# Four parts for the first expert's rows, adapter rows gathered behind the last row gather, products of ones ahead of expert 0

### What does this kernel compute?

```python
# mixture of experts: 8 experts, top 2 per token, cap = 512 rows each
disp = jnp.zeros((E, cap, D)).at[e_flat, p_flat].add(x_rep * kmask[:, None])
h = jax.nn.gelu(jnp.einsum('ecd,edh->ech', disp, w1) + b1[:, None, :], approximate=False)
y = jnp.einsum('ech,ehd->ecd', h, w2) + b2[:, None, :]
out = (y[e_flat, p_flat] * w[:, None]).reshape(N, K, D).sum(axis=1)
# adapters: 8 picked out of 32, each 128 x 128
out = jnp.einsum('k,kod,bsd->bso', weights, W[ids], x) + jnp.einsum('k,ko->o', weights, b[ids])
```

### What was edited?

The gathers of expert 0 each get a semaphore of their own, and its rows are turned, copied and multiplied in four blocks of 128 instead of two of 256, with banks 0 and 5 in turn. The counts of the semaphores for turned and copied rows grow by two throughout. Five bf16 products of ones, 512 columns each, stand ahead of the first turn in TensorE's order; nothing reads what they write. The eight adapter row gathers move behind the last gather of expert 7, and the sum over adapter rows moves from expert 6's place in VectorE's order to expert 7's, ahead of that expert's bias.

```diff
+BRIDGE = 5
-HALF = CAP // 2
...
-        s_xr_first = [sem(f"s_xr_first{i}") for i in range(2)]
+        s_xr_first = [sem(f"s_xr_first{i}") for i in range(SC)]
...
                 if e > 1:
-                    pool.wait_ge(s_xrT, e)
+                    pool.wait_ge(s_xrT, e + SC - 2)
                 for c in range(SC):
                     pool.indirect_dma_start(out=xr_g[:, e % 2, c, :], out_offset=None, in_=xbuf,
                                             in_offset=bass.IndirectOffsetOnAxis(
                                                 ap=row_of[:, e * SC + c:e * SC + c + 1], axis=0)
-                                            ).then_inc(s_xr_first[c // 2] if e == 0 else s_xr_in[e % 2], 16)
+                                            ).then_inc(s_xr_first[c] if e == 0 else s_xr_in[e % 2], 16)
...
-                if 2 <= e < 6:
-                    for i in range(2 * (e - 2), 2 * (e - 2) + 2):
-                        pool.indirect_dma_start(out=a_rows[:, i, :], out_offset=None,
-                                                in_=WA.rearrange("a o d -> (a o) d"),
-                                                in_offset=bass.IndirectOffsetOnAxis(ap=a_idx[:, i:i + 1], axis=0)
-                                                ).then_inc(s_ag, 16)
-
+
+            for i in range(PICKS):
+                pool.indirect_dma_start(out=a_rows[:, i, :], out_offset=None, in_=WA.rearrange("a o d -> (a o) d"),
+                                        in_offset=bass.IndirectOffsetOnAxis(ap=a_idx[:, i:i + 1], axis=0)
+                                        ).then_inc(s_ag, 16)
...
-            for i in range(2):
+            for i in range(SC):
                 act.wait_ge(s_xrT, i + 1)
-                act.activation(xrT_g[:, i * HALF:(i + 1) * HALF], bank[5 * i][:, 0:HALF], ACT.Copy
+                act.activation(xrT_g[:, i * P:(i + 1) * P], bank[5 * (i % 2)][:, 0:P], ACT.Copy
                                ).then_inc(s_xrT_ev, 1)
...
-            def first_half_turned(i):
-                pe.wait_ge(s_xr_first[i], 16 * SC // 2)
-                for c in range(SC // 2):
-                    last = pe.transpose(bank[5 * i][:, c * P:(c + 1) * P], xr_g[:, 0, i * SC // 2 + c, :], ident)
-                last.then_inc(s_xrT, 1)
-
-            def first_half_layer(i):
+            def first_turned(i):
+                pe.wait_ge(s_xr_first[i], 16)
+                if i > 1:
+                    pe.wait_ge(s_xrT_ev, i - 1)
+                pe.transpose(bank[5 * (i % 2)][:, 0:P], xr_g[:, 0, i, :], ident).then_inc(s_xrT, 1)
+
+            def first_layer(i):
                 pe.wait_ge(s_xrT_ev, i + 1)
                 for c in range(HC):
-                    last = pe.matmul(bank[1 + c][:, i * HALF:(i + 1) * HALF], w1_g[:, c * P:(c + 1) * P],
-                                     xrT_g[:, i * HALF:(i + 1) * HALF], start=True, stop=True)
-                    if i == 1:
+                    last = pe.matmul(bank[1 + c][:, i * P:(i + 1) * P], w1_g[:, c * P:(c + 1) * P],
+                                     xrT_g[:, i * P:(i + 1) * P], start=True, stop=True)
+                    if i == SC - 1:
                         last.then_inc(s_f1, 1)
...
             pe.wait_ge(s_kv_act, 4)
-            first_half_turned(0)
+            for i in range(BRIDGE):
+                pe.matmul(bank[0][:, :].rearrange("p (a b) -> p a b", b=P), ones16[:],
+                          ones16[:].unsqueeze(1).to_broadcast([P, 4, P]), start=True, stop=True)
+            first_turned(0)
             pe.wait_ge(s_kv_act, 5)
             pe.wait_ge(s_kv_dve, 3)
             pe.wait_ge(s_w1c, 1)
-            first_half_layer(0)
-            first_half_turned(1)
-            first_half_layer(1)
+            first_layer(0)
+            for i in range(1, SC):
+                first_turned(i)
+                first_layer(i)
...
-                if e == 6:
+                if e == 7:
                     v.wait_ge(s_ag, 16 * PICKS)
```

More of the change, by code:

```diff
@@ L733, in evict_rows @@
             def evict_rows(e):
-                act.wait_ge(s_xrT, e + 2)
+                act.wait_ge(s_xrT, e + SC)
                 act.wait_ge(s_f1, HC * e)
@@ L1037, in turn_rows @@
                 pe.wait_ge(s_xr_in[half], 16 * SC * nth)
-                pe.wait_ge(s_xrT_ev, e + 1)
+                pe.wait_ge(s_xrT_ev, e + SC - 1)
                 for c in range(SC):
@@ L1058, in expert @@
                 if not first:
-                    pe.wait_ge(s_xrT_ev, e + 2)
+                    pe.wait_ge(s_xrT_ev, e + SC)
                     pe.wait_ge(s_w1c, e + 1)
```

### What does the profiler show before the change?

The page is one execution under the profiler, slowest core; times in us unless marked ns, Lnnn a source line. Parts: engine busy times, 40 slices in busy tenths (PEclk is TensorE's granted clock), DMA queues, the critical chain, the costliest instruction groups (busy, mean ns, idle before and its releaser), DMA issues.

```text
span 231.9 us, 4094 instructions
## 1 busy us (share of the span) xinstructions
PE 181.3 (78%) x1128; PEld 142.7 (62%) x1128; DVE 140.4 (61%) x604; ACT 113.6 (49%) x313; POOL 126.3 (54%) x140
## 2 busy tenths in 40 slices
PE   7885999999788876899798798995045777777970
PEld 2674999998686765678367377664033544544750
DVE  4684588889887894178445515441035566779771
ACT  2469788786434695433532523543013444445730
POOL 5232005555566467778778778000678888885230
PEclk9999799999999998899999999999555799999999
DMA  6949992000000001112331322111121111221011
GB/s 209 294 92 342 301 294 89 23 23 25 17 30 27 25 0 48 46 45 79 90 93 38 98 76 60 57 45 47 34 57 45 45 43 36 71 59 45 23 48 45
DMA packets 19768, 18.35 MB, mean 79 GB/s; under 512 B 2544, under 2 KB 16166, under 8 KB 19622
## 3 DMA queue, kind: packets, MB, share of 16 engines
q1 hardware_dynamic: 17370, 13.40, 19.3%
q0 software_dynamic: 2368, 4.73, 7.6%
q10 hardware_dynamic: 12, 0.00, 0.0%
HBM read 13.93 MB, written 4.19 MB: 78 GB/s over the span
## 4 chain that ended last, share of the span: by engine, by line
POOL 45%; issue 20%; PE 16%; DVE 8%; DMA 4%; ACT 4%; DVEq 2%; SPq 0%; POOLq 0%; ACTq 0%
POOL xr_g L552 12%; POOL y_all L575 12%; POOL xh_g L534 6%; POOL a_rows L564 5%; PE bank L1073 5%; POOL rstd L582 3%; PE bank L1063 3%; PE bank L843 3%; POOL h_g L542 2%; POOL rstd L528 2%; DMA expert_rows_in<-xh_g 2%; POOL x_all L523 2%; PE bank L924 1%; DMA xr_g<-expert_rows_in,row_of 1%; DMA expert_rows_out<-y_g 1%
## 5 line engine op out<-in xcount | busy, mean ns | idle before, releaser
L575 POOL DMA_INDIRECT y_all<-expert_rows_out,from_slot x32 | 30.8, 962 | 27.0 <-DMA expert_rows_out<-y_g 18.3
L552 POOL DMA_INDIRECT xr_g<-expert_rows_in,row_of x32 | 34.6, 1082 | 11.6 <-issue 9.1
L743 ACT ACTIVATE h_g<-bank,cols 128x512 f32<-128x512 f32 x32 | 21.7, 687 | 30.9 <-PE bank L1063 30.1
L1073 PE MATMUL bank<-w_all,h_g 128*128 (+1 forms) x256 | 29.9, 275 | 0.0
L1073 PEld LDWEIGHTS bank<-w_all,h_g 128*128 128x128 f32 x256 | 29.3, 192 | 0.5 <-issue 0.5
L1063 PE MATMUL bank<-xrT_g,w_g 128*128 128x512 f32 x56 | 25.2, 592 | 0.0
L528 POOL TENSOR_TENSOR rstd<-ve,cst 128x2 f32<-128x2 f32 x8 | 5.7, 716 | 29.8 <-DVE ve L1344 29.8
L1510 DVE SCALAR_TENSOR_TENSOR x_all<-y_all,gate,x_all 128x128 f32<-128x128 f32 x32 | 10.2, 348 | 15.9 <-DMA y_all<-expert_rows_out,from_slot 15.3
L582 POOL TENSOR_TENSOR rstd<-ve,cst 128x2 f32<-128x2 f32 (+2 forms) x13 | 12.8, 986 | 9.9 <-DVE ve L1564 7.0
L1424 DVE COPY w_g<-w_all 128x512 f32<-128x512 f32 x8 | 3.8, 480 | 22.5 <-PE bank L1063 15.2
L1063 PEld LDWEIGHTS bank<-xrT_g,w_g 128*128 128x128 f32 x56 | 10.1, 190 | 10.0 <-issue 9.8
(11 more groups left out here) (254 smaller groups left out, 510.5 us busy)
## 6 DMA issues: line engine op xcount, KB each, us to landing
w_all<-in_L_ffn_w SPq DMA_DIRECT2D x1, 2048.0 KB, 9.4
expert_rows_out<-y_g SPq DMA_DIRECT2D x8, 256.0 KB, 2.3
mask_i<-in_mask_Bx1xS_ik SPq DMA_DIRECT2D x1, 1024.0 KB, 7.2
expert_rows_in<-xh_g SPq DMA_DIRECT2D x8, 128.0 KB, 1.8
out<-fin_g SPq DMA_DIRECT2D x8, 128.0 KB, 1.8
ctx_all<-in_ctx SPq DMA_DIRECT2D x1, 768.0 KB, 7.7
cst<-in_constants SPq DMA_DIRECT2D x1, 640.0 KB, 4.7
x_all<-in_x SPq DMA_DIRECT2D x2, 256.0 KB, 3.6
```

What stands on the lines that cost most here:

```text
L552: pool.indirect_dma_start(out=xr_g[:, e % 2, c, :], out_offset=None, in_=xbuf, in_offset=bass.IndirectOffsetOnAxis(ap=row_of[:, e * SC + c ...
L575: pool.indirect_dma_start(out=y_all[:, t, k, :], out_offset=None, in_=ybuf, in_offset=bass.IndirectOffsetOnAxis(ap=from_slot[:, k, t:t + 1 ...
L743: act.activation(h_g[:, c, :], bank[1 + c][:, :], ACT.Gelu, bias=cols36[:, bass.ds(HC * e + c, 1)]).then_inc(s_gelu, 1)
L1073: last = pe.matmul(bank[6][:, s * D:(s + 1) * D], h_g[:, c, s * P:(s + 1) * P], w2_all[:, bass.ds(e, 1), c, :].rearrange("p a d -> p (a d) ...
```

### How long did it take before?

| | us |
|---|---|
| time, median of 3 runs (lowest, highest) | 232.75 (232.43, 233.05) |
| the profiled execution's own time | 234.04 |
| its span, first to last instruction | 231.9 |
| busy: TensorE / VectorE / ScalarE / GpSimd | 181.3 / 140.4 / 113.6 / 126.3 |
| GpSimd gathers of expert rows (L552), busy | 34.6 |
| GpSimd gathers of adapter rows (L564), busy | 11.3 |
| GpSimd gathers of results (L575), busy | 30.8 |
| TensorE second layers (L1073) / first layers of experts 1 to 7 (L1063), busy | 29.9 / 25.2 |

### What happened to the run time?

Change in run time: -2.5%.

The kernel after the change took 227.16 us (median of 4 runs, 226.86 to 227.75), beside 232.9 us for the kernel before in the same comparison: a ratio of 0.975, 95% interval 0.971 to 0.979. The profiled execution of after took 227.75 us and has a span of 225.6 us.

What follows compares the result with a forecast made beforehand. GpSimd's issuing was taken to bound the kernel between experts 1 and 6, with TensorE the limit afterwards. Four steps at 7.50 instead of 8.89 us save 5.6: 232.75 - 5.6 gives 227.2 us, range 226.2 to 229.2.

Steps and rivals of the forecast that it cites:

- What bounded the stage: Experts 1 to 6: GpSimd's issuing bounds the kernel, TensorE idles before each turn; adapter gathers hold 13.7 us of issuing.
- How much comes back: Turns of experts 2 to 6: four steps at 7.50 us instead of 8.89 save 5.6 us, TensorE becoming the limit.
- That the row gathers stay ahead: Expert row gathers on GpSimd: four take 5.0 us of issuing, so they stay ahead.
- The four parts and the products of ones: Expert 0: nearly nothing gained; first layer ends about a microsecond earlier, but TensorE waits for expert 1's rows until 97.6.
- That they keep the clock up: Expert 0's first layer: four parts and products of ones keep the clock up; before, halves took 3.53 and 1.99 us.
- The adapter sum: Behind expert 7's gathers: adapter gathers from about 133 to 146, sum done near 152, last second layer ending near 153.7.
- the way to a slower kernel: Sum ahead of the last bias: adapter gathers landing 9 us later would put the kernel end near 234 us.

### Why was the prediction right?

**What bounded the stage.** The prediction said that between expert 1 and expert 6 GpSimd's issuing set the pace and TensorE idled before each turn. That is the main cause of the measured 5.74 us: GpSimd issued eight adapter gathers among the expert rows, and with these gathers and their sum moved alone the kernel took 226.84 us, no more than with the whole change (227.16), while everything else of the change, without the move, took 233.07 us, the time of the kernel before (233.1). One word of that step was too broad: the turn of expert 2 had no wait before the change; the waits, 0.76 to 1.73 us each, stood before the turns of experts 3 to 6. TensorE's timeline of the kernel before, those of experts 3, 4 and 5:

```profile
114.42 0.66 PE L1040 MATMUL bank<-cst,xr_g 128*128 128x128 f32 x4 [1.73 <-DMA xr_g<-expert_rows_in,row_of]
...
122.89 0.66 PE L1040 MATMUL bank<-cst,xr_g 128*128 128x128 f32 x4 [0.81 <-DMA xr_g<-expert_rows_in,row_of]
...
132.23 0.66 PE L1040 MATMUL bank<-cst,xr_g 128*128 128x128 f32 x4 [1.67 <-DMA xr_g<-expert_rows_in,row_of]
```

**How much comes back.** It said that of 13.7 us of issuing only 5.6 come back, because TensorE becomes the limit at 7.50 us per expert instead of 8.89. Measured: 7.45 per expert over four experts, 5.78 us saved. The size of the step was off by 0.05 us per expert, since 7.50 was read from the turns of experts 6 and 7, the first of which still began behind a wait. That the time forecast, 227.2 us, came within 0.04 us of the measured one is luck: the step was 0.2 us too small and the time before that it started from 0.15 us below that of the comparison, and single runs of the kernel after lie up to 0.9 us apart.

**That the row gathers stay ahead.** It put four of them at 5.0 us of issuing, well inside 7.50. They did stay ahead, as no turn from expert 2 on waited, but the price was too low: gathers beside VectorE's large operations took longer to issue, and the four of expert 3 took 7.36 us up to the next (from 102.51 to 109.87), almost the 7.45 of TensorE. Over experts 2 to 6 it was 6.0 us on average, so GpSimd drew ahead: its first gather for expert 7 had to wait 0.92 us for TensorE.

**The four parts and the products of ones.** It said that they bring nearly nothing, since the turn of expert 1 comes next in TensorE's order and waits for that expert's last gather. Without the moved gathers the kernel took 233.07 us against 233.1, a ratio of 1.001 with an interval of 0.997 to 1.005. That time alone does not settle it, since GpSimd's issuing still held experts 3 to 6 there; that the move alone took 226.84 us, no more than with them, does. Expert 0's first layer did end sooner, 10.52 us behind the first gather instead of 11.33, but the turn of expert 1 stayed at 11.6. That expert 1's gathers hold it was shown by leaving out the last two of them: the 1.06 us of idle time before the turn in the kernel after, for which the profile names no releaser, vanished. In the four profiles with such an idle time the turn began 2.51 to 2.60 us behind the start of the last gather's issuing, and the gathers' median from there to landing is 2.6 to 2.7 us before and after. The time with those two gathers left out, 226.92 us, did not fall by the 1.06 us: in its profile 1.67 us were lost ahead of expert 0, where the granted clock was 0.50 for a while.

**That they keep the clock up** was not shown. With the products of ones and four parts no clock fell around expert 0 in two profiles; in a third, with half of expert 1's gathers left out, it fell ahead of the products of ones. Without them it fell in all three profiles, but in one of these, too, ahead of the place where they would stand. What one profile showed is that such a fall costs next to nothing here: with the ones left out, two of the four parts ran slow, 1.3 us were lost, and the turn of expert 1 came 0.16 us later.

**The adapter sum.** It said that the moved gathers would run from about 133 to 146 us, and that their sum, ahead of the last bias, would be done near 152 and the last second layer near 153.7. They ran from 134.62 to 145.77. VectorE's timeline of the kernel after, from the sum to the last bias:

```profile
147.24 0.28 DVE L1478 TENSOR_SCALAR a_sum<-a_rows,w_b 128x128 f32<-128x128 f32 x1 [0.52 <-DMA a_rows<-in_L_ffn_W,a_idx]
147.61 2.92 DVE L1481 SCALAR_TENSOR_TENSOR a_sum<-a_rows,w_b,a_sum 128x128 f32<-128x128 f32 x7
...
151.19 0.29 DVE L1488 TENSOR_SCALAR a_sum<-a_sum,a_mean 128x128 f32<-128x128 f32 x1
153.04 0.69 DVE L1496 TENSOR_TENSOR y_g<-bank,b_b 128x512 f32<-128x512 f32 x1 [1.56 <-PE bank L1071]
```

The sum was done at 151.48, and VectorE then waited 1.56 us for the second layer. So the way to a slower kernel that the prediction named, a sum so late that it holds the last bias, was some 1.6 us from starting to cost, and 1.6 + 5.7 us from making the kernel slower. From the turn of expert 7 to the first result gather it took 15.13 us before and 15.12 after, so moving the sum neither cost nor gained anything.

### What carries over to other kernels?

Where one engine issues transfers for several consumers in program order, every transfer that nobody needs yet can delay all behind it; put it behind the last one that somebody waits for, and check that its own consumer still has slack. The gain is not the issuing time that is freed but the distance to the next limit: read that limit's pace from a stretch that already runs without waits. Work that is ended sooner ahead of a wait that ends at a fixed time is worth nothing until that wait is moved as well.

### What did the runs show of the hardware?

A row gather takes GpSimd 0.94 us to issue, but 1.9 to 2.8 us beside VectorE's large operations on two operands in SBUF. The timelines of the kernel after, VectorE first, then GpSimd:

```profile
106.46 2.28 DVE L1459 TENSOR_TENSOR penalty<-penalty,y_all 128x2048 f32<-128x2048 f32 x1
...
127.48 2.28 DVE L1469 TENSOR_TENSOR vw_all<-vw_all,wvb 128x2048 f32<-128x2048 f32 x1
```

```profile
106.97 2.59 POOL L552 DMA_INDIRECT xr_g<-expert_rows_in,row_of  x1 [0.30 <-issue]
...
127.80 2.77 POOL L552 DMA_INDIRECT xr_g<-expert_rows_in,row_of  x1 [0.92 <-PE bank L1038]
```

Both gathers end 0.8 us behind the end of VectorE's operation (108.74 and 129.76), as if they began only then, and so do the other three stretched beside such operations. Beside the adding of the bias, one of whose two operands lies in PSUM, gathers took 0.94 and 0.95 us (at 123.44 and 138.58); beside two operations with one operand in SBUF, of 1.23 us each, they took 1.38 and 1.66 (at 100.82 and 105.00). The Trainium skill, "SBUF — State Buffer", section "Who interferes with whom", says that a VectorE instruction with two SBUF inputs contends with a GpSimd instruction that reads SBUF; the trace agrees, at 2.59 us against 0.94. Before the change three of the five gathers stretched in this way were the adapters' (mean of all eight 1414 ns, now 1127); now four of five are the expert rows' (mean 1082 ns, now 1172), which costs nothing, because TensorE sets the pace.

The half clock moves about: the granted clock fell to 0.50 somewhere between 84 and 95 us in four of six profiles, at about 91 us in the kernel before and at about 86 us with the adapter gathers moved alone. The work up to there is the same, and so are TensorE's idle times of 0.9 and 0.5 us just ahead of 86 us, behind which the kernel before kept the full clock. A difference of a microsecond in one stage of one profile is therefore read against the stage's own start, not against the time of the whole.
